# Mixes of a linear attention begun one step later, with output groups between the last of them

**Profile.** The page is one execution under the profiler, slowest core; times in us unless marked ns, Lnnn a source line. Parts: engine busy times, 40 slices in busy tenths (PEclk is TensorE's granted clock), DMA queues, the critical chain, the costliest instruction groups (busy, mean ns, idle before and its releaser), DMA issues.

```text
span 1638.6 us, 24251 instructions; the slowest of 8 cores (1623.2 to 1638.6 us)
## 1 busy us (share of the span) xinstructions
PE 1582.1 (97%) x7422; PEld 733.0 (45%) x7568; DVE 992.2 (61%) x1644; ACT 476.3 (29%) x779; POOL 204.5 (12%) x374
## 2 busy tenths in 40 slices
PE   4999999899999999999999999999999999999998
PEld 2444444544444444444444444444444444444443
DVE  4567796642446766777658778786666970251322
ACT  2667673400033333333333333333331100100111
POOL 3111110010011111011011001000111212211110
PEclk9999999999999999999999999999999999999999
DMA  9888868399999999999999998987959999979994
GB/s 219 180 149 159 190 144 165 73 165 176 193 150 171 173 171 165 173 160 174 171 162 168 182 188 145 170 159 155 161 122 272 210 167 161 148 200 265 269 293 137
DMA packets 117292, 289.02 MB, mean 176 GB/s; under 512 B 19968, under 2 KB 34304, under 8 KB 111024
## 3 DMA queue, kind: packets, MB, share of 16 engines
q0 software_dynamic: 54816, 192.44, 67.7%
q1 hardware_dynamic: 57744, 93.98, 21.2%
q10 hardware_dynamic: 4608, 1.05, 0.3%
HBM read 386.15 MB, written 51.74 MB: 267 GB/s over the span
## 4 chain that ended last, share of the span: by engine, by line
PE 77%; DMA 13%; DVE 4%; issue 2%; SPq 2%; ACT 1%; DVEq 0%; POOL 0%; ACTq 0%; POOLq 0%
PE p L953 47%; PE p L975 19%; DMA SD<-STG 6%; PE p L764 5%; DMA BC<-RD 2%; PE p L916 2%; PE p L780 2%; DMA OUT<-XR 1%; DMA RD<-NM 1%; DMA XR<-XFFN 1%; SPq L572 1%; DVE BN L1210 1%; DMA W<-WKQ 1%; DMA XT<-XATT 1%; DVE NM L1266 1%
## 5 line engine op out<-in xcount | busy, mean ns | idle before, releaser
L953 PE MATMUL p<-XNTF,W 128*128 128x512 bf16 x2007 | 464.8, 379 | 2.2
L975 PE MATMUL p<-W,DT 128*128 128x512 bf16 x1757 | 386.5, 379 | 3.3 <-DVE XB L1472 1.3
L953 PEld LDWEIGHTS p<-XNTF,W 128*128 128x128 bf16 x2048 | 200.4, 98 | 241.6
L975 PEld LDWEIGHTS p<-W,DT 128*128 128x128 bf16 x1792 | 175.2, 98 | 214.1 <-issue 3.7
L953 PE MATMUL p<-XS,W 128*128 128x512 bf16 x1003 | 234.8, 379 | 1.1
L764 PE MATMUL p<-XNTA,W 128*128 128x512 bf16 x768 | 173.6, 379 | 3.7 <-DMA W<-WKQ 2.1
L654 POOL DMA_DIRECT2D W<-W x128 | 67.6, 529 | 698.9 <-PE p L953 606.0
L953 PEld LDWEIGHTS p<-XS,W 128*128 128x128 bf16 x1024 | 100.3, 98 | 121.1 <-issue 0.5
L1403 DVE TENSOR_TENSOR SNX<-SNX,p 128x512 f32<-128x512 f32 x64 | 44.0, 687 | 133.1 <-PE p L953 131.8
L1429 DVE TENSOR_TENSOR DT<-DT 128x1024 bf16<-128x1024 bf16 x160 | 110.2, 689 | 15.9 <-ACT DT L1125 6.5
L764 PEld LDWEIGHTS p<-XNTA,W 128*128 128x128 bf16 x768 | 74.2, 98 | 91.3 <-issue 5.2
(11 more groups left out here) (121 smaller groups left out, 1587.4 us busy)
## 6 DMA issues: line engine op xcount, KB each, us to landing
W<-W POOLq DMA_DIRECT2D x128, 512.0 KB, 8.6
W<-TD POOLq DMA_DIRECT2D x64, 512.0 KB, 9.5
PB<-W2U POOLq DMA_DIRECT2D x28, 1024.0 KB, 15.5
TD<-PB SPq DMA_DIRECT2D x28, 1024.0 KB, 17.6
W<-W2U POOLq DMA_DIRECT2D x48, 512.0 KB, 8.9
W<-WKQ POOLq DMA_DIRECT2D x24, 512.0 KB, 10.6
BC<-RD SPq DMA_DIRECT2D x48, 256.0 KB, 7.0
W<-WO POOLq DMA_DIRECT2D x16, 512.0 KB, 12.2
```

The source lines that it names most:

```text
L953: ins = t.matmul(P[b][:, :], w, x_part(p, k), start=(k == 0 and p in (A11B11, S1T1)), stop=(k == 7), skip_group_check=True)
L975: return t.matmul(P[DB[b]][:, :], stationary(r, kp, b // 2), w, start=(kp == 0 and r in (P5, P1, P2)), stop=(kp == 31), skip_group_check=True)
```

**Timings so far.**

| | before |
|---|---|
| time, median of 3 runs | 1639.67 us (1633.17 to 1641.11) |
| the profiled execution's own time | 1640.14 us |
| its span on the slowest core, core 4 | 1638.6 us |
| spans of the eight cores | 1623.2 to 1638.6 us |
| busy share of the span: TensorE, VectorE, ScalarE, GpSimd | 97%, 61%, 29%, 12% |
| granted TensorE clock, mean of each core | 0.995 to 0.998 |

**Computes.**

```python
def reference(x, Wq, bq, Wk, bk, Wv, bv, Wo, bo, R, W1, W2, W3):
    xn = layernorm(x)
    q, k, v = rope(xn @ Wq.T + bq), rope(xn @ Wk.T + bk), xn @ Wv.T + bv   # 16 query, 8 key and value heads of 128
    k, v = repeat(k, 2), repeat(v, 2)
    qp, kp = features(q), features(k)       # sin and cos of a random projection of the normalised row
    kv = einsum('bhsf,bhsd->bsfd', kp, v)   # a sum over heads, token by token
    out = einsum('bhsf,bsfd->bhsd', qp, kv).reshape(b, s, HID)
    s = out @ Wo.T + bo
    hidden = silu(xn @ W1.T) * (xn @ W3.T)  # 8192 wide
    g = silu(fwht(hidden) @ W2.T)
    return x + s * g
```

**Modification.** The first mixes move from step 59 to step 60, while the scores keep their steps, so that mixes follow the scores of their pairs by two steps. There are four tail steps where there were three, and their products come from output groups 0 to 3: 52 of them where there were 42. The rest of groups 0 to 3 (2, 2, 4 and 4 products) follows after the tail.

```diff
-SCORE_STEP, MIX_STEP = 58, 59
-NTAIL = 3
+SCORE_STEP, MIX_STEP = 58, 60
+NTAIL = 4
...
-        BESIDE = [[[(0, range(0, 4))], [(0, range(4, 7))], [(0, range(7, 9))], [(0, range(9, 10))]],
-                  [[(1, range(0, 4))], [(1, range(4, 7))], [(1, range(7, 10))], [(0, range(10, 12))]],
-                  [[(1, range(10, 12))], [(0, range(12, 14))], [(1, range(12, 14))], [(2, range(0, 14))]]]
+        BESIDE = [[[(0, range(0, 4))], [(0, range(4, 7))], [(0, range(7, 8)), (1, range(0, 2))], [(1, range(2, 5))]],
+                  [[(1, range(5, 8))], [(0, range(8, 9))], [(0, range(9, 10))], [(1, range(8, 10))]],
+                  [[(0, range(10, 12)), (1, range(10, 12))], [(2, range(0, 4))], [(2, range(4, 8))],
+                   [(2, range(8, 12))]],
+                  [[(0, range(12, 14)), (1, range(12, 14))], [(3, range(0, 4))], [(3, range(4, 8))],
+                   [(3, range(8, 12))]]]
...
-                if q < 3 and (m % 2 == 0 or m == ms[0]):
+                if q < 4 and (m % 2 == 0 or m == ms[0]):
                     t.wait_ge(s_me, 4 * (m // 2) + 4)
...
-        for q in range(3):
-            attend_out(q, range(14, 16))
-        for q in range(3, 8):
+        for q in range(4):
+            attend_out(q, range(14 if q < 2 else 12, 16))
+        for q in range(4, 8):
             attend_out(q, range(16))
```

**Effect.** About level: a run takes 0.37% less time than it did.

| | before | after |
|---|---|---|
| time, median, measured side by side | 1636.43 us | 1629.81 us |
| ratio after to before | | 0.9963, 95% interval 0.9945 to 0.998 |
| the profiled execution's own time | 1640.14 us | 1629.35 us |
| spans of the eight cores | 1623.2 to 1638.6 us | 1617.0 to 1627.8 us |
| busy share of TensorE on the slowest core | 97% | 98% |

The kernel became 0.37% faster, about 6 us (3 to 9 us by the interval). The median of a few runs that stands with the profile of before is 1639.67 us; the ratio above is from runs of both kernels taken together. The ratios, and the means over runs further down, are of runs that no slowed die lengthened; the medians are of all runs.

What follows compares the result with a forecast made beforehand. TensorE sets the pace, with one hole at the first mix. Filling it saves 4.3 us of wait plus 2.8 us of clock dip, 7.1 us, less small tail waits: 1633 us expected, 0.4% less, range 1626 to 1639 us.

Steps and rivals of the forecast that it cites:

- a step with only scores: Ahead of the first mix: one step of scores alone, 4 x 1.08 = 4.3 us, put where TensorE stood still 4.49 us.
- the clock's dip: First to fourth mix: 6.74 us at granted clock 0.57 against 3.9 us at pace; its 2.8 us should go too.
- The sum of 7.1 us: Saving claimed on the profiled core around the first mixes: 4.3 us of filled wait plus 2.8 us of clock dip.
- a covered wait of 4.3 us: At the first mix: the part of TensorE's 4.49 us standstill that four times 1.08 us of score work fills.
- the first mix would wait no more than 0.2 us: At the first mix: the values' transfer lands at 293.27 as before, leaving a wait of about 0.2 us.
- A wait of about 0.1 us for the copy of a mix: In the tail: a mix's copy, 0.59 us, behind four products of 0.22 us, adds about 0.1 us at two places.
- The feared way: Up to 445.95: 7.1 us lost in a longer wait, plus tail stall 1.2 and dip 2.8 us: 1644 us; slower 0.05.

**Why the prediction was right, and where a step missed.**

It said that a step with only scores would fill the hole in which the first mix waited for its values, that the clock's dip would go with the hole, and that 7 us less on the slowest core would mean 1633 us, inside half a per cent. Measured: 1629.81 us, 0.37% faster (0.2 to 0.55%). The forecast started from 1639.67 us; measured beside the changed kernel, the old one took 1636.43 us. The mechanism was right. That 0.37% lies so near the 0.4% forecast is in part luck, since the gain of one core stood for that of eight, and the rest of the span, for which no gain was counted, was shorter too (by 1.7 us on the mean core of the profiles).

- **The main cause is the filled wait, with the clock behind it.** Before, TensorE stood still ahead of the first mix for 3.1 to 5.3 us on every core (4.2 us on the mean), until the values of one step had landed by DMA. After, that wait is gone, because four pairs of scores and 16 value products, work that needs none of these values, stand in its place. From the first scores to the ninth output group a core took 67.9 us before and 62.7 us after on the mean. With the wait alone put back into the new order it took 68.3 us, the kernel's time was within 0.2% of the kernel before (ratio 0.9984, 0.9966 to 1.0002), and the mean span of a core over the timed runs was 1630.7 us against 1631.5 us.
- **The dip was a separate price, rightly counted.** From the first to the fourth mix core 4 took 6.74 us at a granted clock of 0.57, where 3.9 us is the pace; all eight cores dipped there, to 0.57 to 0.72. After, the clock is 1.00 there on every core. With 20 products that compute nothing used put into the hole of the old order, the clock stayed at 1.00 on seven of the eight cores, and on the six whose wait was nearly covered the stretch from the first scores to the ninth output group took 66.2 us, where it had taken them 67.8 us: the dip is had back even by useless work. The Trainium skill, on the page "TensorE: Matmul & The Clock Gate", section "Part 1: The HAM clock gate", says that the array's clock is throttled by default and that activity releases the throttle. The trace agrees, with 0.57 behind an idle wait of 4.49 us and 1.00 where the wait is filled.
- **The sum of 7.1 us was core 4's, not the chip's: the term that was mis-sized.** It took a covered wait of 4.3 us and a dip of 2.8 us from the slowest core, core 4, which gained 7.3 us. The mean gain of the eight cores is 5.2 us, for two reasons. The old price differed by core: on the mean it was 4.2 us of wait and 2.1 us of dip (6.0 us from the first to the fourth mix, against 3.9 us). And a wait of TensorE that the prediction did not see takes back 1.0 us on the mean, 1.1 to 2.65 us on four cores (they stand that far above the shortest, 61.7 us): a value addition on VectorE waits for a transfer to free its buffer (4.22 us on core 2), the masks of the first scores stand behind it, and the fifth pair of scores waits 0.5 to 1.64 us for a mask. The Trainium skill, on the same page, states under "Architectural detail: the array is 16× 32×32, not 1× 128×128" that VectorE is a strict FIFO. The trace agrees: the masks of core 2 start at 284.94, behind the addition that waited until 282.28 and three more operations.
- **That the first mix would wait no more than 0.2 us held in one profile and not in another.** In the profile after the change no core waited longer. With the later mixes and the tail of before, where the order up to the tail is the same, two cores still waited 1.48 and 2.69 us there, and six waited 0.9 to 1.6 us for a mask; the stretch took 65.3 us on the mean. Over the timed runs that kernel's mean span of a core was 5.6 us below that of the kernel before all the same.
- **The tail was judged rightly.** A wait of about 0.1 us for the copy of a mix was allowed for at two places. The timeline after shows 0.1 us lost at one place, on every core: on core 4 a mix and its four products take 1.19 us from 321.42, where the next ones take 1.08 us. The new output groups are not what brought the gain: with the mixes later but the tail's products as before, the ratio was 0.9959 (0.9941 to 0.9977), no worse than with the full change.
- **The gain was not given back behind the stage.** The feared way, a longer wait on the weight differences at the start of the feed-forward part (2.75 us on core 4 before), did not come: that wait is gone after, and the part of the span behind the changed stretch took 1279.5 us on the mean of the cores, 1281.2 us before.
- **What stays open.** Some cores lose about 7 us in the rest of the span, three before and one after. On core 6 before it is a wait of 3.18 us for VectorE in the down projection and a granted clock of 0.53 and 0.62 in the 8 us behind it, together some 6.8 us; on core 1 after it is the same (2.98 us, then 0.61 and 0.54). On core 4 before it is mostly the wait on the weight differences, with 0.58 in the 4 us behind it. Why these waits come and go between cores and executions, in kernels with and without the gain, isn't shown. Nor is how much of the 6 us they took or gave in the timed runs; single profiles give 5.2 us to the stretch that was changed and 1.7 us to the part behind it, on the mean of the cores.

**What to carry to other kernels.**

Where an engine in program order meets a transfer too early, look for ready work of the same length to put ahead of the wait: nothing was made faster here, one step of scores changed places with an idle stretch. Price such a wait on TensorE with the clock behind it (2.8 us beside 4.49 us on core 4), and read the price on every core, not on the slowest alone. Then ask which other engine waits on the same transfer: a late transfer can come back through a buffer ring and an engine queue, as it did here through VectorE.

**What the runs showed of the hardware that was not expected.**

With 20 products that compute nothing put ahead of the first mix in the old order, core 0 still waited 2.76 us there. In the wait itself the granted clock read 1.00; it was 0.60 in the 4.27 us behind it, when TensorE was working again. On core 1 of the same execution a wait of 2.20 us left the clock at 1.00, as did the wait of 1.64 us at the scores on core 2 after the change. Here the price of a wait stood in the rows behind it, and some waits had none.
